# Filters ahead of the weights, the weight fold inside the convolution, and a first image taken from SBUF

**Profile.** The page is one execution under the profiler, slowest core; times in us unless marked ns, Lnnn a source line. Parts: engine busy times, 40 slices in busy tenths (PEclk is TensorE's granted clock), DMA queues, the critical chain, the costliest instruction groups (busy, mean ns, idle before and its releaser), DMA issues.

```text
span 3881.0 us, 82989 instructions
## 1 busy us (share of the span) xinstructions
PE 3703.2 (95%) x21010; PEld 2694.6 (69%) x21010; DVE 2904.3 (75%) x9312; ACT 2464.9 (64%) x5250; POOL 1717.8 (44%) x2439
## 2 busy tenths in 40 slices
PE   4999995999999999999999999999999999999986
PEld 2555543777777777777777777777777777777774
DVE  1333333588888888888888888888888888888875
ACT  2444432566767676766677766767767767766765
POOL 1111153555444444444545544444555445554531
PEclk9999997999999999999999999999999999999996
DMA  7677752545444445545555444555555545555432
GB/s 169 170 188 183 193 143 60 137 124 138 137 135 135 135 137 139 138 136 139 137 138 139 137 137 135 138 139 139 138 138 139 139 137 139 138 139 139 127 107 60
DMA packets 402346, 535.27 MB, mean 138 GB/s; under 512 B 218554, under 2 KB 378794, under 8 KB 382762
## 3 DMA queue, kind: packets, MB, share of 16 engines
q1 hardware_dynamic: 387852, 513.23, 48.5%
q10 hardware_dynamic: 14272, 20.04, 2.4%
HBM read 296.64 MB, written 236.50 MB: 137 GB/s over the span
## 4 chain that ended last, share of the span: by engine, by line
PE 64%; issue 8%; POOL 5%; DVE 4%; DMA 2%; ACT 1%; DVEq 0%; POOLq 0%; SPq 0%; ACTq 0%
PE psum L1043 11%; PE psum L1037 10%; PE psum L1077 8%; PE psum L1057 6%; PE psum L1065 5%; POOL h_norm L737 4%; PE psum L1106 4%; PE psum L1088 3%; PE psum L1099 3%; PE psum L1129 3%; PE psum L1113 2%; PE psum L1136 2%; PE psum L1087 2%; PE psum L1086 2%; PE psum L1049 2%
## 5 line engine op out<-in xcount | busy, mean ns | idle before, releaser
L720 POOL TENSOR_TENSOR scales<-sums,minus_half 112x4 f32<-112x4 f32 (+1 forms) x480 | 638.9, 1333 | 915.7 <-DVE sums L890 829.0
L766 POOL TENSOR_TENSOR both<-plus,minus 128x224 f32<-128x224 f32 (+2 forms) x768 | 463.9, 624 | 735.4 <-DVE minus L956 667.0
L1043 PE MATMUL psum<-hid,w_sb 128*96 128x448 f32 x1344 | 542.2, 539 | 0.1
L1037 PE MATMUL psum<-hn,w_sb 96*128 96x448 f32 x1344 | 540.5, 542 | 0.9 <-ACT hn L787 0.8
L414 PE MATMUL c_psum<-c_xt,c_toeplitz 128*112 128x448 f32 x1152 | 459.6, 542 | 20.3 <-ACT c_toeplitz L343 20.3
L802 ACT ACTIVATE hid<-psum,b_sb 128x448 f32<-128x448 f32 x672 | 411.3, 634 | 86.2 <-PE psum L1037 50.3
L451 DVE TENSOR_SCALAR c_h<-c_psum,c_bias 112x448 f32<-112x448 f32 x192 | 199.0, 1037 | 356.7 <-PE c_psum L414 356.7
L737 POOL TENSOR_SCALAR h_norm<-h,sums,scales 112x96 f32<-112x96 f32 x896 | 455.7, 521 | 0.7 <-PE psum L1030 0.3
L820 ACT ACTIVATE uw<-psum,spec 128x224 f32<-128x224 f32 (+2 forms) x768 | 360.0, 523 | 136.9 <-PE psum L1077 134.2
L1077 PEld LDWEIGHTS psum<-inner_dft,inner 112*128 112x128 f32 x2816 | 367.5, 193 | 59.5 <-issue 50.1
L1037 PEld LDWEIGHTS psum<-hn,w_sb 96*128 96x128 f32 x1344 | 251.1, 191 | 197.9 <-issue 170.0
(11 more groups left out here) (103 smaller groups left out, 6851.9 us busy)
## 6 DMA issues: line engine op xcount, KB each, us to landing
outer_spectrum<-outer SPq DMA_DIRECT2D x224, 336.0 KB
inner<-outer_spectrum SPq DMA_DIRECT2D x32, 1764.0 KB, 11.2
c_xpad<-x SPq DMA_DIRECT2D x96, 392.0 KB, 10.4
h_tokens<-c_h SPq DMA_DIRECT2D x24, 1568.0 KB, 7.3
h<-h_tokens SPq DMA_DIRECT2D x32, 1176.0 KB, 18.1
x_sb<-x SPq DMA_DIRECT2D x32, 1176.0 KB, 7.5
residual_stream<-t SPq DMA_DIRECT2D x224, 168.0 KB, 2.2
inner_inverse<-unmixed SPq DMA_DIRECT2D x224, 168.0 KB, 2.2
```

The lines of the kernel that those rows point to most:

```text
L720: nc.gpsimd.tensor_tensor(scales[which][:, at:at + w], su[:, :, 5], minus_half[:, 0:w], ALU.pow).then_inc(ready.sem, 1)
L766: last = nc.gpsimd.tensor_tensor(both[:, g % 2, kind, 0:w, k * PT // 2:(k + 1) * PT // 2], half(plus), half(minus), ALU.subtract if k else ...
L1037: pe.matmul(bank("M1", c, m, CW, 128), w1_sb[:, m * 128:(m + 1) * 128], hn[:, c * CW:(c + 1) * CW], start=True, stop=True).then_inc(m1_mad ...
L1043: last = pe.matmul(dst, w2_sb[:, m, :], hid[:, c % 2, m, :], start=(m == 0), stop=(m == KF - 1))
```

**Timings so far.**

| | us |
|---|---|
| median of three runs | 3881.64 |
| profiled execution, its own time | 3882.75 |
| its span in the trace | 3881.0 |
| TensorE (PE) busy | 3703.2 (95%) |
| PE busy in 0 to 60 us | 11.85 |
| PE busy in 560 to 640 us | 29.92 |
| PE busy in 1100 to 1400 us | 298.75 |
| PE busy in 3840 to 3881 us | 20.60 |
| a filter load (192 KB) from issue to landing, median in 0 to 110 us | 4.4 |
| issue of the last store | 3874.97 |

**Task.**

```python
# x: (32, 96, 56, 56) float32
def layer0(x):                                   # depthwise 7x7, layer norm, MLP, residual
    h = conv7x7_depthwise(x) + conv_b            # NCHW -> NHWC
    h = layernorm(h) * ln_g + ln_b
    h = gelu(h @ w1 + b1) @ w2 + b2              # 96 -> 384 -> 96
    return to_nchw(h) * layer_scale + x

def spectral(t):                                 # t: (32, 3136, 96)
    h = relu(bn1(t @ aw1.T))                     # 96 -> 192
    X = fft(h, axis=1, norm="ortho")             # over the 3136 tokens
    xr = relu(X.real * rd - X.imag * idg + rb)   # rd, idg: diagonals of r and i
    xi = relu(X.imag * rd + X.real * idg + ib)
    y = ifft(xr + 1j * xi, axis=1, norm="ortho").real
    return bn2(y @ aw2.T)

def ffn(t):                                      # operands rounded to fp8 (5, 2), sums to fp16
    return qlinear(relu(qlinear(t, W1, b1)), W2, b2)

t = tokens(layer0(x))
t = t + spectral(layernorm(t))
t = t + ffn(layernorm(t))
```

**Change tried.** The transform's load moves behind the second x load, and the weights' loads are dealt over the first four steps, which are written out. The batch norms are folded on 36 partitions of 8 values while the last steps run, and spread through DRAM; VectorE folds the weights at the start of the last step, and the centring product runs on TensorE within it. The first image's x and 22 of its 24 token planes are loaded during the step before the last, into space that the padded planes had; the last two planes are copied in SBUF. The block of constant rows is gone. The first image is normalised by VectorE, in seven parts. First counts of semaphores are dealt over five engines, the steady loop's jump back is hinted and its head placed at the start of a fetch block, and the last output is stored in halves from two queues.

```diff
 def credit_all(nc, signals):
-            for signal in signals:
+            for signal in signals[0::5]:
                 signal.credit(sp)
+   ... (gpsimd, scalar, tensor, vector take [1::5] to [4::5])
 # convolution phase
             load_x(0, 0)
+            load_x(1, 1)
             sp.dma_start(transform, fa_c...).then_inc(transform_loaded, 16)
-            load_x(1, 1)
-            for dst, src in loads:
-                sp.dma_start(dst, src, ...).then_inc(weights_loaded, 16)
             def part(n, g, slot, has_next, has_second):
                 if has_second:
                     load_x(n + 2, slot)
+                elif has_next:
+                    sp.wait_ge(batch_norms, FOLD_STEPS)
+                    sp.dma_start(bn_dram[0, :]..., raw.scale[:, 1, :]).then_inc(bn_stored, 16)
+                    sp.dma_start(bn_dram[1, :]..., raw.scale[:, 2, :]).then_inc(bn_stored, 16)
+                    sp.wait_ge(blocked.sem, blocked.at(NPART - 1))
+                    for s in range(2):
+                        sp.wait_ge(h_stored[s].sem, h_stored[s].at(NPART // 2 - 2))
+                    sp.wait_ge(bn_stored, 32)
+                    for dst, row, at in (...):                       # five spread loads
+                        sp.dma_start(dst[:, :], bass.AP(bn_dram...)).then_inc(bn_loaded, 16)
+                    sp.dma_start(shared.h[:, 0:NPART - 2, :, :]..., h_dram[0:NPART - 2, ...]...).then_inc(image_loaded, 16)
+                    sp.dma_start(shared.x_sb, x_img[0:1, :, :]...).then_inc(image_loaded, 16)
+                else:
+                    sp.wait_ge(weights_folded, 1)
+                    sp.dma_start(wts.outer_dft[PT:PT + 1, :, :], first_row...).then_inc(row_moved, 16)
                 sp.wait_ge(h_ready.sem, h_ready.at(n))
                 store(n, slot)
+            def load_weights(n):                                     # after each of steps 0 to 3
+                for dst, src in loads[n::EARLY]:
+                    sp.dma_start(dst, src, ...).then_inc(weights_loaded, 16)
-            parts(sp, part)
+            parts(sp, part, load_weights)
 # VectorE, convolution phase
+                if not has_next:
+                    dve.wait_ge(weights_loaded, 16 * len(loads))
+                    dve.wait_ge(bn_loaded, 80)
+                    fold_weights(nc, dve, wts, raw, dve_done, weights_folded, centre, first_row)
...
+                if not has_second:
+                    nc.vector.tensor_copy(shared.h[:, n, :, :]..., h[:, slot, 0, :, :, :]).then_inc(image_copied, 1)
-            dve.wait_ge(weights_loaded, 16 * len(loads))
-            fold_weights(nc, dve, wts, raw, batch_norms, dve_done)
 # image phase
-            with eng.Fori(2, NB - 1) as n:
+            with nc.Fori(2, NB - 1, engines=[eng.engine], hint_back_edge=True,
+                         head_slot={eng.engine: 0}) as n:
                 turn("steady", n)
-        constant_rows(nc, wts, inner, back, act1, hn[:, 0:C], psum)
         credit_all(nc, signals)
 # GpSimd, turn "start"
+                    for c in range(NC):
+                        nc.gpsimd.tensor_tensor(scales[0][:, at], sums[0][:, at, 5], minus_half[:, at], ALU.pow
+                                                ).then_inc(first_deviation, 1)
 # VectorE, turn "start"
+                    for c in range(NC):
+                        dve.wait_ge(first_deviation, c + 1)
+                        for j in range(CH):
+                            last = nc.vector.tensor_scalar(h_norm[:, c % 3, j, :]..., h[:, :, q, :],
+                                sums[0][:, q, 3:4], scales[0][:, q:q + 1], ALU.add, ALU.mult)
+                        last.then_inc(h_normed.sem, 1)
 # turn "end": SyncE stores half 0 of the output, ScalarE half 1
+        def store_half(eng, n, half):
+            rows = slice(C // 2 * half, C // 2 * (half + 1))
+            eng.dma_start(out_img[bass.ds(n - 2, 1), rows, :]..., result[rows, :]).then_inc(out_stored.sem, 16)
```

More of the change, by code:

```diff
@@ L42 @@
 FIRST_X = BX - 4
+EARLY = 4
 SLOTS_T = 4
-FOLD_STEPS = 11
+FOLD_STEPS = 5
 LN0_EPS, LN_EPS, BN_EPS = 1e-5, 1e-5, 1e-5
@@ L81, in _ @@
         def _(sp):
-            for signal in signals:
+            for signal in signals[0::5]:
                 signal.credit(sp)
+        @block.gpsimd
+        def _(pool):
+            for signal in signals[1::5]:
+                signal.credit(pool)
+        @block.scalar
+        def _(act):
+            for signal in signals[2::5]:
+                signal.credit(act)
+        @block.tensor
+        def _(pe):
+            for signal in signals[3::5]:
+                signal.credit(pe)
+        @block.vector
+        def _(dve):
+            for signal in signals[4::5]:
+                signal.credit(dve)
 def before(n, k, per, ring):
@@ L187, in hybrid_layers, with conv_phase @@
                                  bn2, fw1, fb1, fw2, fb2, ident_c, fa_c, fb_c, ib_c, ia_c)
-            conv_phase(nc, x_img, filters, f_dram, conv_b, ident_c, fa_c, h_dram, wts, raw, loads)
-        image_phase(nc, x_img, h_dram, t1_dram, g_dram, v_dram, wts, out_img)
-def conv_phase(nc, x_img, filters, f_dram, conv_b, ident_c, fa_c, h_dram, wts, raw, loads):
+            conv_phase(nc, x_img, filters, f_dram, conv_b, ident_c, fa_c, h_dram, bn_dram, wts, raw, loads, shared)
+        image_phase(nc, x_img, h_dram, t1_dram, g_dram, v_dram, wts, shared, out_img)
+def conv_phase(nc, x_img, filters, f_dram, conv_b, ident_c, fa_c, h_dram, bn_dram, wts, raw, loads, shared):
     NB = x_img.shape[0]
@@ L207, in conv_phase @@
         toeplitz = sb("c_toeplitz", [KB, CC, 2, TAPS, BX])
-        h = sb("c_h", [PT, 2, NB, NYB, 2, CC])
+        h = shared.conv_h[0:PT, :].rearrange("p (s b y e c) -> p s b y e c", s=2, b=NB, e=2, c=CC)
+        centre = sb("c_centre", [C, C])
+        first_row = sb("c_first_row", [1, ROWS])
         psum = ctx.enter_context(nc.psum_tensor("c_psum", [128, 8, 512], F32))
@@ L236, in conv_phase @@
         h_ready = Signal(ctx, nc, "c_h_ready", NSUM)
-        h_stored = [Signal(ctx, nc, f"c_h_stored{s}", 1, 16) for s in range(2)]
+        h_stored = shared.h_stored
+        bn_stored = ctx.enter_context(nc.semaphore("bn_stored"))
+        bn_loaded = ctx.enter_context(nc.semaphore("bn_loaded"))
+        weights_folded = ctx.enter_context(nc.semaphore("weights_folded"))
+        centred = ctx.enter_context(nc.semaphore("centred"))
+        image_loaded = ctx.enter_context(nc.semaphore("first_image_loaded"))
+        row_moved = ctx.enter_context(nc.semaphore("first_row_moved"))
+        image_copied = ctx.enter_context(nc.semaphore("first_image_copied"))
         credit_all(nc, x_loaded + filter_loaded + h_stored
@@ L250, in move_first, with parts @@
             return min(NT, 2 * c + c // 2)
-        def parts(eng, part):
-            with eng.Fori(0, NPART // 2 - 1) as g:
+        def parts(eng, part, between=lambda n: None):
+            for n in range(EARLY):
+                part(n, n // 2, n % 2, True, True)
+                between(n)
+            with eng.Fori(EARLY // 2, NPART // 2 - 1) as g:
                 part(g * 2, g, 0, True, True)
@@ L292, in part @@
                 store(n, slot)
-            parts(sp, part)
+            def load_weights(n):
+                for dst, src in loads[n::EARLY]:
+                    sp.dma_start(dst, src, allow_slow_non_contiguous=True).then_inc(weights_loaded, 16)
+            parts(sp, part, load_weights)
             sp.wait_ge(weights_loaded, 16 * len(loads))
-            for slot in range(2):
-                sp.wait_ge(h_stored[slot].sem, h_stored[slot].at(NPART // 2 - 1))
+            sp.wait_ge(bn_loaded, 80)
+            sp.wait_ge(image_loaded, 32)
+            sp.wait_ge(row_moved, 16)
         @block.gpsimd
@@ L410, in part @@
                         pe.wait_ge(filter_ready.sem, filter_ready.at(n, c))
+                    if k == NSUM - 2 and not has_next:
+                        pe.wait_ge(weights_folded, 2)
+                        pe.matmul(psum[0:C, 0, 0:H2], centre[:, :], wts.aw1[:, :], start=True, stop=True).then_inc(centred, 1)
                     pe.wait_ge(h_ready.sem, h_ready.at(n, k - 4))
@@ L434, in _, with keep_transform @@
             dve.wait_ge(consts_loaded, 32)
[L435 to L443, removed]
+            def keep_transform(n):
+                if n:
+                    return
+                dve.wait_ge(transform_loaded, 16)
+                columns = transform.rearrange("p (q m) -> p q m", m=2 * K1)
+                for j in range(2):
+                    for part_ in range(2):
+                        at, count = NS * (2 * j + part_), NS - j
+                        nc.vector.tensor_copy(wts.outer_dft[0:PT, :, at:at + count],
+                                              columns[:, :, K1 * part_ + j:K1 * (part_ + 1):2]
+                                              ).then_inc(transform_kept, 1)
+                        if j:
```

(116 more changed lines are left out.)

53 lines of the change are left out of this document (33 added, 20 removed).

**Outcome.** New time over old: 0.9859, so faster.

The kernel took 3827.78 us (median of 4, 3825.61 to 3828.30), the one before 3882.0 us in the same rounds: ratio 0.9859, 95% interval 0.9842 to 0.9876. That is 54 us less, inside the predicted range of 3801 to 3834 us, and 10 us above the predicted 3818. The profiled execution took 3827.79 us, its span is 3826.0 us.

A forecast was written before the change was run, and what follows sets the result against it. TensorE was taken to bound the steady loop (busy 298 of every 300 us), so gains come at seams: 3881.6 less 19 (start), 38 (gap), 5 (loop) and 1 (last store) gives 3818.6 us; predicted 3818, range 3801 to 3834.

The forecast's parts named there:

- the gap between the convolution and the image phase: Last convolution add to first image-phase product: fold, constant rows and load leave the path; some 19 us instead of 57, 38 saved.
- The step on the start: First filters' loads: without weights' loads ahead, first product at about 34 us instead of 55; 2 us back, 19 gained.
- The step on the loop: Steady loop's jump back: a hint gives at most 0.4 us in each of 28 turns, 11 us; 5 taken.
- The way to come out slower: Steady loop: heads' new places make TensorE stall 5.5 us per turn, 154 us, kernel about 3970 us; slower 0.03.
- The step on the last store: End of the kernel: last store takes 6.0 us from issue to end; two halves save about 1 us.

**Why the prediction held in the total and missed in three of its parts.**

The main cause of the 54 us is the gap between the convolution and the image phase, in which TensorE has nothing to do but the first image's transposes: 56.85 us from the last convolution add to the first product of the first image before, 18.69 us after, 38.16 us less. The prediction had 38. Its reasons held too: the fold of the batch norms, the constant rows, the first counts of the semaphores and the load of the first image stood between the last add and the first statistics of the first image, 33.1 us, and 3.2 us are left of them. The rest, 8.3 us, is VectorE normalising behind seven short powers in place of GpSimd's 11.26 us behind one long one. Two runs undid one piece each: with the first image's tokens loaded from DRAM again the gap grew by 10.6 us and the kernel took 3837.73 us, and with the normalisation back on GpSimd the stretch from statistics to product was 23.75 us again and the kernel took 3840.77 us, against 3827.78. Behind these longer gaps the rest of the image phase took 3233.45 and 3238.15 us, and 3229.96 us behind the short one, so nothing is made up for later. The totals agree, with 9 and 10 us more by the ratios to the kernel before, but are weaker evidence: kernels with the short gap differ by as much, 3835.80 us with the hint kept and the loop's head not placed. The fold, constant rows and counts were not undone alone; their share, about 19 of the 38 us (38.16 less 10.6 and 8.3), is read from the timelines.

That the total came within 10 us is in part luck, as two errors partly cancelled: the start was promised 19 us and start and convolution together gained 0 to 6 in the five traces with this convolution code, while the part behind the first image product gained 7.5 to 17 us where the loop and the last store were promised 6.

The step on the start failed. It said: the first filters' loads wait behind the weights' loads, so without those the first product comes at 34 us instead of 55, the dealt loads cost 2 us later, and 19 us remain. The first half was mis-sized: the wait for a load, 18.24 us, did go, but the product came at 43.12 us. The filters' way has a part ahead of the loads, the store of the spread filter rows into DRAM, which shares the DMA engines with x either way (their busy share is 1.0 in both kernels until the filters' loads go out). The loads were issued at 30.45 us, later than the 27.42 us of before, and ScalarE's own work in order then fills the time to 41.55 us. The second half was wrong: not 2 but 6 to 12 us were given back. The weights' loads stand behind a step's store and so in front of the next x load in SyncE's queue, and in one step they held that queue for 15 us, four column loads of 0.2 to 0.5 KB for 9.69 us of it. TensorE waited 14.2 to 18.1 us for blocks in the first steps of five traces, 8.3 us before the change, and the last convolution add ended between 571.32 and 577.35 us, where it had ended at 577.40. With each step's weights issued behind its x load, over three steps instead of four, TensorE waited 6.2 us, the last add came at 564.17 us and the kernel took 3817.65 us, 10 us less than the changed kernel. That the first steps were bound by bytes is ruled out by this run, as the bytes are the same.

The step on the loop was low in size and right in kind. It said: VectorE stalls up to 5.9 us per turn, TensorE feels at most 0.4 us of it, so 5 us, 11 at the most. The hint and the placed head, put into the kernel before with nothing else, gave 10 us (3874.56 beside 3885.61): nearly the whole of the bound, of which the sum took half. TensorE waited 9.1 us for the stalled line of VectorE between 900 and 3400 us before the change, and not at all in any trace with the hint. It also waited 3.5 us for the reload of the inverse spectrum; that this hung on the stall is not shown, as 3.0 and 3.3 us of it were still there in two of the traces with the hint. In the trace of that kernel the part behind the first image product is 6.8 us shorter than before, in the traces of the changed kernel and its variants with the hint 7.5 to 17 us; what makes the difference stays open.

The way to come out slower was more real than its chance of 0.03: it foresaw that the stall at the jump lands on TensorE, which bounds the loop, 154 us, about 3970 us. Without the hint and the placed head, and with all else of the change, the kernel took 4034.43 us: the stall had moved from VectorE, where TensorE had work for all but some 0.4 us of it, to ScalarE just ahead of an activation that TensorE waits for, 4.25 us per turn, with a granted clock of 0.50 for some 5.6 us behind it and 0.97 over the turn. Which part of the change moved it is not shown; the loop's own work is the same. The forecast named TensorE's own stall; it was ScalarE's. So hint and head are worth 10 us beside the old code and 207 us beside the new, and without them the change as a whole would have lost.

That the stall is the fetching of code is borne out by the instruction queue: 199 packets before, 311 where a turn took 105.74 us, 32 and 35 with the hint; in ten turns of the loop 60, 100 and, in the changed kernel, none; and two of them inside one stall of each kernel without the hint. The Trainium skill, page "Runtime: NRT & Kernel Launch", section "Instruction fetch mechanics", says that a taken branch whose target is not in the engine's window of two pages of code forces a fetch of the target before execution goes on. The rows without the hint agree, at 5 to 6 us a turn; how the hinted loop comes by its code without a packet in that queue is not shown.

The step on the last store was wrong in sign and small: it promised 1 us for two halves. One store of 1176 KB had landed in 5.6 us; the halves from two queues landed in 5.7 and 6.6 us, in every trace of the changed kernel and its variants, and the span ends 7.1 us after the issue (3818.92 to 3826.0) instead of 6.0. The Trainium skill, page "DMA: Bandwidth & Descriptors", section "Rules for kernel authors", says of transfers to disjoint halves of the partitions not to bother, as they serialize; the trace agrees that the halves gain nothing.

**What to carry to other kernels.**

Between two phases of a kernel, list everything from the last result of the one to the first product of the other: there TensorE has next to nothing to do, and in these traces no microsecond removed there was lost again later. When loads are moved out of the way at the start, look at what then stands behind them in the same queue; here a step's weights held it for 15 us, so issue the load that the next step needs first. After any edit ahead of a long loop, look for waits on "issue" at the loop's jump on every engine, and hint the jump: here the same stall cost 0.4 to 0.6 us a turn on one engine and 7.5 us on another.

**What the runs showed of the hardware that was not expected.**

- A stall of 5 to 6 us at the loop's jump fell on VectorE in one kernel and on ScalarE in another with the same loop body: 98.89 us per turn with it on VectorE, 105.74 us with it on ScalarE, 98.25 to 98.50 us with the hint.
- GpSimd's power took 31.03 us for 112x192 elements and 15.68 us for 128x96, but 1.64 us for the same 288 values as 36x8.
- The same convolution code, first product at 42.5 to 43.1 us, ended at 571.32 to 577.35 us in five traces.
